# First loads in pieces and balancing on 128 partitions in a vision tower

## The edit

The first group's weights and images are loaded in three pieces of 5, 6 and 7 contraction tiles plus the rest, ahead of data and tables; the second group's images in two pieces. TensorE waits for a piece ahead of its first matmul on it, and for data, tables and DVE's small products only ahead of the first queries. `average_kernel` moves into DVE's pipeline, behind the first group's rotated keys. Balancing works on a tile `tall` of 128 partitions: tokens 0 to 63 of images 0 to 31 on the lower half and of images 32 to 63 on the upper, 32 rows of 8 experts each, and the 65th tokens of all images as a 33rd row on the lower half. Ten matmuls spread the gates into that form, nine gather them again by expert. The first layer's semaphores are allocated apart and cleared and freed at the start of `moving_average`. Two tables are added (`list_of_image`, `image_in_list`).

```diff
+def cleared_later(nc, prefix, names):
+    return namedtuple("Signals", names)(*(nc.alloc_semaphore(name=prefix + n) for n in names.split()))
...
+        FIRST = ((0, 5, S.first0, S.first0), (5, 11, S.first1, S.first1), (11, KT, S.first2, S.x0))
+        SECOND = ((0, 9, S.second0), (9, KT, S.x1))
+        first_waits = {0: ((S.first0, 32),), 5: ((S.first1, 32),), 11: ((S.first2, 32), (S.x0, 32))}
+        second_waits = {0: ((S.second0, 16),), 9: ((S.x1, 32),)}
...
+            for k0, k1, w_done, done in FIRST:
+                sp.dma_start(w[:, k0 * DIM:k1 * DIM], A["tok_w"][:, k0 * DIM:k1 * DIM]).then_inc(w_done, 16)
+                sp.dma_start(x[0][:, k0 * GP:k1 * GP], A["x"][0][:, k0 * GP:k1 * GP]).then_inc(done, 16)
+            sp.dma_start(w[0:KREST, KT * DIM:], A["tok_w_rest"]).then_inc(S.first2, 16)
+            sp.dma_start(x[0][0:KREST, KT * GP:], A["x_rest"][0]).then_inc(S.x0, 16)
             sp.dma_start(R.data[:, :], A["data"]).then_inc(S.data_in, 16)
-            sp.dma_start(w[:, 0:KT * DIM], A["tok_w"]).then_inc(S.wmade, 16)
-            sp.dma_start(w[0:KREST, KT * DIM:], A["tok_w_rest"]).then_inc(S.wmade, 16)
+            sp.dma_start(R.tables[:, :], A["tables"]).then_inc(S.setup, 16)
+            for k0, k1, done in SECOND:
+                sp.dma_start(x[1][:, k0 * GP:k1 * GP], A["x"][1][:, k0 * GP:k1 * GP]).then_inc(done, 16)
+            sp.dma_start(x[1][0:KREST, KT * GP:], A["x_rest"][1]).then_inc(S.x1, 16)
...
-            load(0, 0)
-            sp.dma_start(R.tables[:, :], A["tables"]).then_inc(S.setup, 16)
-            load(1, 1)
...
                 for k in range(k0, k1):
+                    for signal, loaded in pieces.get(k, ()):
+                        pe.wait_ge(signal, loaded)
...
             def queries(g, h):
+                if isinstance(g, int) and g == 0:
+                    pe.wait_ge(S.data_in, 16)
+                    pe.wait_ge(S.setup, 16)
+                    pe.wait_ge(S.wmade, 2)
...
-            pe.wait_ge(S.data_in, 16)
-            pe.wait_ge(S.setup, 16)
-            pe.wait_ge(S.wmade, 33)
...
-            average_kernel(nc, dve, R, (powers, square, kernel), then, S)
...
                 if exists(g - 1):
                     save_logits(g - 1)
+                if isinstance(g, int) and g == -2:
+                    average_kernel(nc, dve, R, (powers, square, kernel), then, S)
                 if exists(g + 3):
                     tokens(g + 3, 1 - p)
...
+        nc.clear_and_free_semaphores(list(R.first_layer))
...
+            dve.wait_ge(S.spread, 1)
+            then(nc.vector.tensor_scalar(tall[:, 0:ROWS - 1, :].rearrange("p (q l) e -> p q l e", q=GI),
+                                         banks[2][:, 0:IMAGES * E // 2].rearrange("p (l q e) -> p q l e", q=GI, e=E),
+                                         1e-10, None, ALU.max))
+            nc.vector.tensor_scalar(tall[0:HALF, ROWS - 1, :], banks[2][0:HALF, IMAGES * E // 2:(IMAGES + 2) * E // 2],
+                                    1e-10, None, ALU.max).then_inc(S.balanced, 1)
             for it in range(ITERS):
-                nc.vector.tensor_reduce(colsum[:, :], gates.rearrange("t b e -> t e b"), AX.X, ALU.add).then_inc(S.col_sum, 1)
+                dve.wait_ge(S.balanced, it + 1)
+                nc.vector.tensor_reduce(colsum[:, :], tall[:, 0:ROWS - 1, :].rearrange("p r e -> p e r"), AX.X,
+                                        ALU.add).then_inc(S.col_sum, 1)
                 dve.wait_ge(S.col_done, it + 1)
-                then(nc.vector.reciprocal(cinv[:, :], banks[0][0:TOKENS, 0:E]))
-                then(nc.vector.tensor_tensor(gates, gates, over_rows(cinv), ALU.mult))
-                then(nc.vector.tensor_reduce(rowsum[:, :], gates, AX.X, ALU.add))
+                then(nc.vector.reciprocal(cinv[:, :], banks[0][:, 0:E]))
+                then(nc.vector.tensor_tensor(tall[:, :, :], tall[:, :, :], over_rows(cinv), ALU.mult))
+                then(nc.vector.tensor_reduce(rowsum[:, :], tall[:, :, :], AX.X, ALU.add))
                 then(nc.vector.reciprocal(rinv[:, :], rowsum[:, :]))
-                if it < ITERS - 1:
-                    then(nc.vector.tensor_tensor(gates, gates, over_cols(rinv), ALU.mult))
...
+                nc.vector.tensor_tensor(tall[:, :, :], tall[:, :, :], over_row_sums(rinv), ALU.mult).then_inc(S.balanced, 1)
+            dve.wait_ge(S.balanced, ITERS + 1)
+            nc.vector.tensor_tensor(last_rows[:, :, :], wide(T("list_of_image", IMAGES).unsqueeze(2), [IMAGES, LISTS, E]),
+                                    wide(tall[0:HALF, ROWS - 1, :].unsqueeze(1), [IMAGES, LISTS, E]),
+                                    ALU.mult).then_inc(S.listed, 1)
...
+            pe.wait_ge(S.scaled, 1)
+            flat = R.gates1[:, :, :].rearrange("t g n -> t (g n)")
+            for h in range(2):
+                nc.tensor.matmul(banks[2][h * HALF:(h + 1) * HALF, 0:IMAGES * E // 2], T("ident", HALF)[:, 0:HALF],
+                                 flat[0:HALF, h * IMAGES * E // 2:(h + 1) * IMAGES * E // 2], start=True, stop=True)
+            ident = R.tables[HALF:TOKENS, TABLES["ident"][0]:TABLES["ident"][0] + P]
+            for e in range(E):
+                mm = nc.tensor.matmul(banks[2][0:HALF, IMAGES * E // 2:(IMAGES + 2) * E // 2],
+                                      flat[PATCHES:TOKENS, :].rearrange("t (i e) -> t i e", e=E)[:, :, e],
+                                      ident[:, HALF - e:HALF - e + E], start=(e == 0), stop=(e == E - 1))
+            mm.then_inc(S.spread, 1)
             for it in range(ITERS):
+                pe.wait_ge(S.balanced, it + 1)
+                nc.tensor.matmul(banks[0][:, 0:E], T("ones", HALF), tall[0:HALF, ROWS - 1, :], start=True, stop=False)
                 pe.wait_ge(S.col_sum, it + 1)
-                nc.tensor.matmul(banks[0][0:TOKENS, 0:E], T("ones", TOKENS)[:, 0:TOKENS], colsum[:, :], start=True,
-                                 stop=True).then_inc(S.col_done, 1)
+                nc.tensor.matmul(banks[0][:, 0:E], T("ones"), colsum[:, :], start=False, stop=True).then_inc(S.col_done, 1)
+            pe.wait_ge(S.balanced, ITERS + 1)
+            for q in range(GI):
+                for h in range(2):
+                    here = slice(h * HALF, (h + 1) * HALF)
+                    nc.tensor.matmul(banks[1][here, q * PATCHES:(q + 1) * PATCHES],
+                                     tall[here, q * E:(q + 1) * E, :].rearrange("p l e -> p (l e)"),
+                                     R.tables[here, TABLES["ident"][0] + h * HALF:TABLES["ident"][0] + (h + 1) * HALF],
+                                     start=True, stop=True)
             pe.wait_ge(S.listed, 1)
-            for q in range(GI):
-                mm = nc.tensor.transpose(banks[1][:, q * TOKENS:(q + 1) * TOKENS],
-                                         final[:, q, :, :].rearrange("t l e -> t (l e)"),
-                                         T("ident", TOKENS)[:, 0:TOKENS])
+            mm = nc.tensor.matmul(banks[1][:, GP:GP + GI], last_rows[:, :, :].rearrange("i l e -> i (l e)"),
+                                  T("image_in_list", IMAGES), start=True, stop=True)
             mm.then_inc(S.turned, 1)
```

More of the change, by code:

```diff
@@ L76 @@
               ("same_image", GI * HEADS), ("head_mask", 4 * HEADS), ("parity", 2), ("causal", TOKENS),
-              ("mean", P), ("iota_p", 1), ("iota", P), ("block_base", 1), ("ones", P),
+              ("mean", P), ("iota_p", 1), ("iota", P), ("block_base", 1), ("list_of_image", P // EXPERTS1), ("image_in_list", GI),
+              ("ones", P),
               ("list_of", P // EXPERTS1), ("slots_of_expert", EXPERTS1 * TOP), ("slot_of", TOP)]
@@ L322, in embed_and_attend @@
         banks = [ctx.enter_context(nc.psum_tensor(f"a_bank{i}", [P, 512], F32)) for i in range(8)]
-        S = named_semaphores(R.ctx, nc, "a_", ATTN + "mean_done var_done sd_ready inverse h_done setup x0 x1 embedded ht_ready q_done k_done v_done rope_a "
-                  "rope_ka rope_swapped kt_ready q_sum qt_ready v_ready tail_done tok_saved log_saved feat_saved ht_saved zeroed wmade v_cleared data_in step kernel_done")
+        S = R.first_layer = cleared_later(nc, "a_", ATTN + "mean_done var_done sd_ready inverse h_done setup x0 x1 embedded ht_ready q_done k_done v_done rope_a "
+                  "rope_ka rope_swapped kt_ready q_sum qt_ready v_ready tail_done tok_saved log_saved feat_saved ht_saved zeroed wmade v_cleared data_in step kernel_done "
+                  "first0 first1 first2 second0")
         x = [sb(f"x{i}", [P, (KT + 1) * GP]) for i in range(2)]
@@ L381, in embed @@
             def embed(g, p, count, k0, k1):
+                pieces = {0: first_waits, 1: second_waits}[g] if isinstance(g, int) and g < 2 else {0: ((x_sem[p], 32 * count),)}
                 if k0 == 0 and k1 > 0:
-                    pe.wait_ge(x_sem[p], 32 * count)
                     wait_past(pe, S.ht_ready, g)
                 for k in range(k0, k1):
```

(34 more changed lines are left out.)

## The computation

```python
tokens = jnp.einsum('bpi,hi->bph', patches, W) + b          # [64, 64, 128], from 2352 values
tokens = jnp.concatenate([cls, tokens], axis=1) * pos_embed # 65 tokens
...
def sinkhorn(gates):                                        # gates: all 4160 tokens x 8 experts
    t = jnp.log(jnp.clip(gates, 1e-10))
    for _ in range(8):
        t = t - logsumexp(t, axis=-2)                       # over the tokens
        t = t - logsumexp(t, axis=-1)                       # over the experts
    return jnp.exp(t)
vals, idx = top_k(transpose(cg), m)                         # per expert, the best tokens
gate_values = vals > 0.5
```

## The kernel as it stood

| what | value |
|---|---|
| device time, median of 3 runs | 719.04 us (717.06 to 719.79) |
| device time of the profiled execution | 718.69 us |
| its span in the profile | 716.8 us |
| TensorE (PE) matmuls busy | 571.3 us, 80% |
| VectorE (DVE) busy | 474.5 us, 66% |
| ScalarE (ACT) busy | 337.3 us, 47% |
| GpSimd (POOL) busy | 249.7 us, 35% |

### Its profile

How to read it: one execution, slowest core, us unless ns; L and a number is a source line. 1 busy time by engine, 2 the same in 40 slices (tenths; PEclk the granted TensorE clock), 3 DMA queues, 4 the chain that set the end, 5 groups by cost and what they waited for, 6 DMA issues and landing times. The chain is left out here.

```text
span 716.8 us, 20735 instructions
## 1 busy us (share of the span) xinstructions
PE 571.3 (80%) x8461; PEld 475.6 (66%) x8461; DVE 474.5 (66%) x903; ACT 337.3 (47%) x871; POOL 249.7 (35%) x251
## 2 busy tenths in 40 slices
PE   1999999999999999786249979966799999972013
PEld 1778888888888888675147469865677777761012
DVE  4176676777777777754724657755798888945883
ACT  0012444444444444544216348820688887865610
POOL 6243444444443333320102206642355555530001
PEclk9999999999999999978569999988899999985555
DMA  9454333323333379400350077000000000001210
GB/s 370 171 193 166 119 112 123 116 122 134 134 134 134 134 185 140 52 2 2 118 126 1 1 100 133 8 1 1 2 5 1 0 0 0 3 3 48 71 30 4
DMA packets 35988, 57.38 MB, mean 80 GB/s; under 512 B 19536, under 2 KB 32960, under 8 KB 33376
## 3 DMA queue, kind: packets, MB, share of 16 engines
q1 hardware_dynamic: 35842, 56.60, 27.9%
q0 software_dynamic: 96, 0.07, 0.0%
HBM read 50.12 MB, written 6.54 MB: 79 GB/s over the span
## 5 line engine op out<-in xcount | busy, mean ns | idle before, releaser
L388 PE MATMUL a_bank<-a_x,a_tok_w 128*128 128x256 f32 (+1 forms) x608 | 150.4, 390 | 15.8 <-DVE a_ht L635 15.8
L388 PEld LDWEIGHTS a_bank<-a_x,a_tok_w 128*128 128x128 f32 (+1 forms) x608 | 113.3, 192 | 37.4 <-issue 21.1
L749 POOL TENSOR_TENSOR a_qp<-a_cosine,a_swapped 128x260 f32<-128x260 f32 x16 | 15.1, 944 | 176.2 <-DVE a_swapped L583 176.2
L130 POOL TENSOR_TENSOR a_qt<-a_qp,data 128x512 f32<-128x512 f32 x64 | 73.3, 1177 | 2.1 <-POOL a_qp L749 1.7
L288 ACT ACTIVATE a_at<-a_bank 65x256 f32<-65x256 f32 x128 | 38.9, 390 | 24.9 <-PE a_bank L265 24.9
L562 DVE SCALAR_TENSOR_TENSOR a_ht<-a_bank,data 128x256 f32<-128x256 f32 x16 | 7.7, 483 | 64.8 <-PE a_bank L388 64.8
L1176 POOL TENSOR_TENSOR base<-h_tok,bias 65x512 f32<-65x512 f32 x16 | 30.2, 1893 | 38.6 <-ACT h_tok L1159 38.5
L1556 POOL TENSOR_TENSOR b_e<-b_e,b_inv 128x585 f32<-128x585 f32 (+1 forms) x32 | 35.5, 1110 | 22.2 <-DVE b_inv L1406 22.2
L265 PE MATMUL a_bank<-a_mix,a_e 64*65 64x64 f32 x1024 | 38.5, 227 | 2.4 <-ACT a_at L288 2.4
L201 ACT ACTIVATE a_e<-a_e 128x390 f32<-128x390 f32 (+1 forms) x48 | 24.1, 510 | 32.2 <-DVE a_e L181 32.1
L265 PEld LDWEIGHTS a_bank<-a_mix,a_e 64*65 64x65 f32 x1024 | 34.1, 140 | 6.2 <-issue 3.9
(11 more groups left out here) (268 smaller groups left out, 1454.4 us busy)
## 6 DMA issues: line engine op xcount, KB each, us to landing
a_x<-in_x SPq DMA_DIRECT2D x16, 2304.0 KB, 7.9
lag_rows<-a_kernel SPq DMA_DIRECT2D x1, 4192.5 KB, 39.9
lags<-lag_rows SPq DMA_DIRECT2D x1, 2112.5 KB
out<-e_plain SPq DMA_DIRECT2D x16, 130.0 KB
expert_weights<-in_w SPq DMA_DIRECT2D x2, 1024.0 KB, 6.1
lags<-lag_rows SPq DMA_DIRECT2D x1, 2047.5 KB
base<-places SPq DMA_DIRECT2D x1, 1560.0 KB
a_tok_w<-in_tok_w SPq DMA_DIRECT2D x1, 1152.0 KB, 6.4
```

The source lines that it names most:

```text
L130: nc.gpsimd.tensor_tensor(qt[:, b * BLOCKS * P:(b + 1) * BLOCKS * P].rearrange("p (c h i) -> p c h i", i=qb, h=HEADS), wide(by_image[:, b, ...
L388: mm = nc.tensor.matmul(banks[0][:, 0:GP], w[0:rows, k * DIM:(k + 1) * DIM], x[p][0:rows, k * GP:(k + 1) * GP], start=(k == 0), stop=(k == ...
```

## On the chip

The kernel now needs 1.5% less time.

| what | before | after |
|---|---|---|
| device time, median | 718.05 us | 706.38 us (704.68 to 709.66) |
| ratio, 95% interval | | 0.9848 (0.9818 to 0.9878) |
| profiled execution, its span | 718.69, 716.8 us | 706.67, 704.9 us |

What follows compares the result with a forecast made beforehand. The prediction took TensorE to bound the front, starting only at 15.80 us behind the tables, and DVE to be the chain at the end. Sum: 719.0 - 10.5 - 6.7 = 701.8 us; predicted 702 us, range 698 to 707.

Steps and rivals of the forecast that it cites:

- the sign: Whole kernel: faster 0.95, same 0.03, slower 0.02; strongest way to slower reaches 721 us.
- First embedding sooner: Front, TensorE: first embedding ends near 16 to 16.5 us instead of 26.6, everything behind moves up about 10.5 us.
- The impulse response should hide: DVE, first layer: moved impulse response overlaps the second group's embedding and should hide; if not, delay of its full 7.5 us.
- Balancing: End, DVE chain: half the columns save 1.36 us in each of eight iterations, 10.9 in all; net about 6.7 us.
- The matmul in the chain of each iteration: Balancing iteration, TensorE: the 128-wide matmul may take 0.1 us more.
- Going to 128 partitions and back: Around balancing: about 38 more matmul instructions, partly hidden, some 3.5 us exposed, plus 0.7 us of DVE.
- Giving the semaphores back: Semaphores of the first layer, cleared and freed: should cost nothing visible.

## Afterwards

### Why the prediction was right on the sign and 6 us too hopeful

**The forecast** was 17.2 us: 10.5 from an earlier start and 6.7 from the balancing, 702 us. Measured were 11 us (ratio 0.9848; 718.05 to 706.38 us). What was gained has two causes: TensorE's early start alone took the kernel to 0.9899 of its time before (7.3 us), the balancing on 128 partitions alone to 0.9937 (4.5 us); by the traces, at the steps they touch, they are 6.2 and 5.7 us. The main cause of what was missed is the impulse response of the moving average (`average_kernel` on DVE), which was moved in front of the second group of images: with it left out of the changed kernel the ratio is 0.9786, 4.5 us less (give or take 3, an estimate from the two intervals). With it put ahead of everything on DVE, all its work kept, the balancing began 9.6 us sooner than in the kernel before instead of 6.2, so by the trace it is the place that costs and not the work; the ratio of that run, 0.9826 (0.9800 to 0.9853), does not stand clear of the changed kernel's.

**First embedding sooner: right, 9.6 us for 10.5.** The embedding of the first group, with its loads in pieces, was said to end near 16 to 16.5 us; it ended at 17.0. The tables landed at 15.9, said to be near 15, and the last weights of the third piece at 12.8, not 11; TensorE waited 0.4 us for them.

**"The impulse response should hide": this step failed.** The impulse response, 7.5 us on DVE in the kernel before, was moved as if it would keep its length and fit into the 8.6 us of the second group's embedding. It started at 21.44 us, 2.7 us after that embedding had begun, and grew to 9.4 us, so the second group's tokens started 3.3 us after TensorE had finished them. At its old length it would have ended at 28.9, still 1.5 us after that embedding (27.4): the late start and the growth each cost part of the delay. TensorE then stood 1.6 us ahead of the second group's queries and 1.96 ahead of its scores. Its granted clock also fell, to a mean of 0.74 over these scores and 0.55 over the queries behind them (1 is 2.4 GHz, 0.5 is 1.2): 2.71 and 1.94 us for work that takes 2.09 and 1.14 at full clock. In the trace of the early start alone, with the same first layer, it fell elsewhere: to 0.63 over the second group's queries, with its scores at full clock; so where it falls is not tied to one step of the changed kernel. The lead over the kernel before, 9.6 us at the end of the first embedding, was 4.9 when the last tokens were embedded (6.4 in the trace of the early start alone); without the impulse response it was still 9.0 there.

It grew because both factors of its small products lie in SBUF while GpSimd spreads the queries, reading SBUF as well: four products that take 0.17 to 0.19 us otherwise took 0.94 to 1.07. They ended at 23.28, 24.38, 25.43 and 26.48, each within 0.1 us of the end of one of GpSimd's four (22.14 plus steps of 1.08, an estimate from 4.31 us for the four). With the second factor in PSUM and the place unchanged, they took 0.16 to 0.19. This agrees with the Trainium skill, page "SBUF — State Buffer", section "Who interferes with whom": a DVE instruction with two SBUF inputs contends with a GpSimd instruction that reads SBUF, not with one that only writes. The other half of that rule shows too: while GpSimd only filled memory (the impulse response first in the queue), the products took 0.18. So the time of a row read from one place was carried to another with a different neighbour. The old 7.5 us had a delay in them as well: a copy of 2.16 us, beside GpSimd's filling of memory, that took 0.17 in the new place. Without it the growth would have been 3.9 us and not 1.9.

How much of the end time the collision alone makes is not settled: the run with the second factor in PSUM won 2.4 us at the second tokens and as much at the last ones, but in its trace they were gone where the balancing begins, behind a stretch in which nothing was changed.

**Balancing: right in kind, 5.7 us for 6.7.** DVE's operations shrank as said: column sum 0.63 us (0.61 forecast), products and row sum 0.44 (0.43), reciprocal 0.38 (0.36). The matmul in the chain of each iteration was mis-sized: on 128 partitions it took 0.61 us instead of 0.40, 0.21 more and not 0.1. It now also adds onto a first matmul for the 33rd row; which of the two made it longer was not separated. There was a slip in the sum too: the forecast's own sizes give 1.32 us saved in an iteration, not 1.36. It saved 1.19: 9.5 us over eight. Going to 128 partitions and back cost 3.8 us, forecast 4.2: 2.66 more ahead of the first column sum, since the ten spreading matmuls take 3.15 us on TensorE, and 1.13 more behind the last iteration.

**Giving the semaphores back: right, nothing seen.** In `moving_average` TensorE waited 1.36 us ahead of its first matmul before and 1.37 after.

**What is not of the change.** Between the last tokens of the embedding and the balancing no instruction was changed but for the semaphores, yet that stretch took 361.3 to 365.7 us in the traces of all the kernels (362.7 before, 361.4 after). TensorE's granted clock differs there from trace to trace; the parts are read at the steps they touch, not at the end alone. Rows of the windows view (us, length, busy time and count of PE, PEld, DVE, ACT, POOL, PEclk, DMA share, GB/s) for one part of that stretch, first the kernel before, then the kernel after:

```profile
292.00:345.00 53.00, 38.67 (x660) 30.74 (x660) 29.58 (x48) 22.57 (x53) 8.81 (x11) 0.80 0.04 5
```

```profile
287.00:336.10 49.10, 34.75 (x661) 27.08 (x660) 29.48 (x48) 22.52 (x53) 8.81 (x11) 0.88 0.04 5
```

With the same counts but for one matmul, this part took 3.9 us less in the kernel after, at the higher granted clock (0.88 for 0.80). A later part went the other way: a part with 448 matmuls on record took 24.0 us before (500 to 524, clock 0.83), and with 449 it took 25.4 us after (492 to 517.4, clock 0.73).

### What to carry to other kernels

Work that is moved into the shadow of another engine need not keep its length: look at what GpSimd does in the new place, count the DVE instructions there whose operands both lie in SBUF, and price each at the end of the GpSimd instruction that is running. Ask what stands behind it in the queue and when that is wanted; here 3.3 us of delay of one small DVE operation cost about 4 us (3.8 in the traces at the balancing, 4.5 by the device times). When a DVE loop is spread over more partitions, the elementwise work halves beyond its fixed part, but the matmul that sums over partitions can get longer (here from 0.40 to 0.61 us) and stands in the same chain.

### What the runs showed of the hardware

- A DVE product of 16 or 32 columns with both factors in SBUF took 0.94 to 1.07 us instead of 0.17 to 0.19 while GpSimd's products of 128 x 512 ran, and GpSimd lost nothing by it: four took 4.31 us with these DVE products beside them and 4.29 without any. Beside a longer DVE product with both factors in SBUF (1105 columns, 1.88 us) GpSimd did lose: in the second group one of its four took 2.14 us instead of about 1.07, and the four 5.36.
- A copy of 16 columns from SBUF to SBUF took 4.71 us while GpSimd filled 64 x 8192 elements, and ended with that fill (7.86 us, the fill 7.83). While GpSimd's products ran, such a copy took 1.03 us; one that started 0.01 us ahead of them took 0.17.
- Waits of TensorE of 1.57 and 1.96 us ahead of the second group's scores stood before a granted clock of 0.54 and 0.74 over these scores (3.53 and 2.71 us); after waits of 0.80 and 0.29 us they ran at 1.00 (2.09 us). Ahead of the second group's queries a wait of 1.75 us stood before a clock of 0.63 and one of 1.60 before 1.00, so the length of a wait alone does not tell what follows.
